# Gates laid out gate by gate in PSUM, row copies built from f16 digits, two HD buffers, and side work moved to other steps

### Which function is being tuned?

```python
x = x + involution(ln_c(x))              # 7x7, weights made per pixel from conv1, batch norm, relu, conv2
t = tokens(x)                            # (4, 3136, 64)
t = t + experts(ln_t(t))                 # 16 experts of 64 -> 128 -> 64, the best two by softmax are mixed
x = from_tokens(t)
x = x + conv3x3(ln_c(x))                 # the low-rank weights sum to one 3x3 kernel
t = tokens(x)
def step(h, c, z):                       # z: one layer-normed token of each image
    i = sigmoid(z @ U_i + b_i + h @ V_i)
    g = tanh(z @ U_c + b_c + h @ V_c)
    o = sigmoid(z @ U_o + b_o + h @ V_o)
    c = h * c + i * g                    # h takes the forget gate's place
    h = o * tanh(c)
    return h, c
t = t + scan(step, ln_t(t))
return from_tokens(t)
```

### What was edited?

- The gates of a PSUM bank are laid out (gate, batch, column) in place of (column, batch, gate). A prefill product now writes 112 neighbouring words, where it wrote every third; a step's gate product writes 4 words that are 28 apart, where they were 3 apart, and ScalarE reads them so.
- GpSimd makes the two f16 digits of the normed rows (XD2, XD4: two products and two subtractions of 128x112 more a row). TensorE duplicates them with four f16 products per tile in place of two f32 ones; ScalarE writes XS and X4S with one copy of 128 partitions each in place of two of 64; VectorE's two subtractions go, and XH and X4H with them.
- SEL, DP, BX and ONEH have 128 partitions in place of 64 or 33; the new ones hold zeros in SEL and BX.
- HD has two buffers, and the product that makes it waits for the expert output products of two groups before, not of one.
- Side work stands in other slots: the spread products of the norm (RSB) in two slots of four f32 half products each, the mask DM in three, the convolution's products, the prefills, the duplicates and the expert outputs elsewhere, and the prefills of the next first half ahead of the expert outputs within a slot. Two waits for the output copy have left VectorE's step for its side work.

```diff
-MEAN_AT, XC_AT, SQ_AT, VAR_AT, VE_AT, RSB_AT, RSC_AT = (0, 1), (1, 2), 3, (4, 5), 6, 10, 11
+MEAN_AT, XC_AT, SQ_AT, VAR_AT, VE_AT, RSB_AT, RSC_AT = (0, 1), (1, 2), 3, (4, 5), 6, (10, 11), 12
...
-EX0, EXP = 11, 5
+EX0, EXP = 12, 5
...
-W3_AT = [(s + 7, s + 8) for s in H1_AT[:-1]] + [(H1_AT[-1] + 5, H1_AT[-1] + 6)]
+W3_AT = [(s + 8, s + 9) for s in H1_AT[:-1]] + [(H1_AT[-1] + 5, H1_AT[-1] + 6)]
...
-CONV_AT = [2, 6, 8, 8, 20, 25, 30, 35, 49]
-LOGIT_AT, LG_AT, MAX_AT, IDX_AT, NM_AT, TANH_AT, PW_AT = 15, 17, 22, 27, 23, 26, 28
-IXF_AT, DM_AT, DT_AT, DP_AT, DPLO_AT = 3, (4, 5), 9, 10, 11
-DUP_AT, XS_AT, XSLO_AT = 50, 51, 52
-DUPX_AT, XH4_AT, XL4_AT = (40, 45), 46, 47
-OUT3_AT, OUT2_AT = 53, 54
+CONV_AT = [2, 6, 7, 14, 19, 24, 29, 34, 39]
+LOGIT_AT, LG_AT, MAX_AT, IDX_AT, NM_AT, TANH_AT, PW_AT = 16, 18, 23, 28, 24, 27, 29
+GAT_AT, IXF_AT, DM_AT, DT_AT, DP_AT, DPLO_AT = 0, 3, ((4, 5), (6, 8)), 9, 10, 11
+DUPX_AT, X4_AT = 44, 47
+DUP_AT, XS_AT = 54, 55
+OUT3_AT, OUT2_AT = 54, 55
+OUT_FREE_AT = (13, 48)
 PRODUCTS = 3 + 2 * 3
-PRE1_AT = {3: (0, 1, 2), 6: (3, 4), 7: (5, 6, 7, 8)}
-PRE0_AT = {51: (0, 1), 52: (2, 3), 53: (4, 5, 6, 7), 54: (8,)}
+PRE1_AT = {3: (0, 1, 2, 3, 4), 6: (5, 6, 7, 8)}
+PRE0_AT = {51: (0, 1, 2), 52: (3, 4), 53: (5, 6), 54: (7, 8)}
...
+        XD2 = sb("XD2", [128, 2, TOK], F16)
+        XD4 = sb("XD4", [128, 2, TOK], F16)
...
-        SEL = sb("SEL", [64, 2, E, HID], F16)
-        DP = sb("DP", [64, TOK], F16)
+        SEL = sb("SEL", [128, 2, E, HID], F16)
+        DP = sb("DP", [128, TOK], F16)
...
-        gates = [g[:, 0:HALF * B * 3].rearrange("z (t b k) -> z t b k", b=B, k=3) for g in GATES]
+        gates = [g[:, 0:HALF * B * 3].rearrange("z (k b t) -> z t b k", b=B, k=3) for g in GATES]
...
+            for k, (xd, xn) in enumerate(((XD2, XN2), (XD4, XN4))):
+                s = 2 * k + 1
+                pool.tensor_tensor(xd[:, 0].rearrange("z (q w) -> z q w", q=Q), XC[:, s], RSB[:, s], ALU.mult).then_inc(xd_step, 1)
...
+            for xd, xn in ((XD2, XN2), (XD4, XN4)):
+                pool.tensor_tensor(xd[:, 1], xn[:, :], xd[:, 0], ALU.subtract).then_inc(xd_step, 1)
...
-                    pool.wait_ge(w3_done, 1 + NG * j + k)
-                    pool.tensor_tensor(HD[:, :, :, :].rearrange("z e p n -> z (e p n)"), VV[:, :], DBS[:, :],
+                    pool.wait_ge(w3_done, NG * j + k)
+                    pool.tensor_tensor(HD[:, k % 2].rearrange("z e p n -> z (e p n)"), VV[:, :], DBS[:, :],
                                        ALU.mult).then_inc(hd_done, 1)
...
-                act.activation(XS[0:64, :], H1B[0:64, 0:2 * TOK], ACT.Copy).then_inc(xhi_done, 1)
-                act.activation(XH[64:128, :], H1B[64:128, 0:2 * TOK], ACT.Copy).then_inc(xhi_done, 1)
+                act.activation(XS[:, :], H1B[:, 0:2 * TOK], ACT.Copy).then_inc(xs_done, 1)
...
-            if t == XSLO_AT:
-                dve.wait_ge(xhi_done, 1 + 2 * j + 2)
-                dve.tensor_tensor(XS[64:128, :], H1B[64:128, 0:2 * TOK], XH[64:128, :], ALU.subtract).then_inc(xslo_done, 1)
...
             if k < 3:
-                return pe.matmul(gates[c].rearrange("z t b k -> z (t b) k")[:, :, SLOT[k]],
-                                 BX[:, k].rearrange("z m c -> z (m c)"), ONEH[:, :], start=(k == 0), stop=False,
-                                 skip_group_check=True)
+                return pe.matmul(GATES[c][:, SLOT[k] * TOK:(SLOT[k] + 1) * TOK], BX[:, k].rearrange("z m c -> z (m c)"),
+                                 ONEH[:, :], start=(k == 0), stop=False, skip_group_check=True)
...
+        def duplicate(pe, bank, xd):
+
+            for p in range(2):
+                for d in range(2):
+                    last = pe.matmul(bank[:, p * TOK:(p + 1) * TOK], IDUP[:, d, p, :], xd[:, d, :],
+                                     start=(p == 0 and d == 0), stop=(d == 1), skip_group_check=True)
+            return last
...
-            if t == RSB_AT:
-                pe.wait_ge(rs_step, 1 + RSN * j + 3)
-                pe.wait_ge(dbs_done, 1 + NG * j)
-                spread_rs(pe, 0, 4).then_inc(rsb_done, 1)
+            for k in range(2):
+                if t == RSB_AT[k]:
+                    if k == 0:
+                        pe.wait_ge(rs_step, 1 + RSN * j + 3)
+                        pe.wait_ge(dbs_done, 1 + NG * j)
+                    last = spread_rs(pe, 2 * k, 2 * k + 2)
+                    if k == 1:
+                        last.then_inc(rsb_done, 1)
```

More of the change, by code:

```diff
@@ L95, in build_program @@
         XN4 = sb("XN4", [128, TOK])
+        XD2 = sb("XD2", [128, 2, TOK], F16)
+        XD4 = sb("XD4", [128, 2, TOK], F16)
         X4S = sb("X4S", [128, 2 * TOK], F16)
-        X4H = sb("X4H", [128, 2 * TOK], F16)
         RES2A = sb("RES2A", [128, Q, W])
@@ L131, in build_program @@
         GBB = sb("GBB", [TOK, 2, E])
-        SEL = sb("SEL", [64, 2, E, HID], F16)
-        DP = sb("DP", [64, TOK], F16)
+        SEL = sb("SEL", [128, 2, E, HID], F16)
+        DP = sb("DP", [128, TOK], F16)
         DH = sb("DH", [2 * E, TOK], F16)
         XS = sb("XS", [128, 2 * TOK], F16)
-        XH = sb("XH", [128, 2 * TOK], F16)
         LG = sb("LG", [TOK, 2, E])
@@ L149, in build_program @@
         DBS = sb("DBS", [128, EG * 2 * TOK])
-        HD = sb("HD", [128, EG, 2, TOK])
+        HD = sb("HD", [128, 2, EG, 2, TOK])
         S1 = sb("S1", [LR, C, 9])
@@ L164, in build_program @@
         BH = sb("BH", [33, 3, C], F16)
-        BX = sb("BX", [33, 3, 2, C], F16)
-        ONEH = sb("ONEH", [33, TOK], F16)
+        BX = sb("BX", [128, 3, 2, C], F16)
+        ONEH = sb("ONEH", [128, TOK], F16)
         VF = sb("VF", [128, 3, C])
@@ L179, in build_program @@
         ID = sb("ID", [128, 128])
-        IDUP = sb("IDUP", [128, 2, 128])
+        IDUP = sb("IDUP", [128, 2, 2, 128], F16)
         MEAN = sb("MEAN", [128, 128])
@@ L205, in sems @@
             return [sem(n) for n in names.split()]
-        (ld_x, ld_rest, ld_w, ld_inv, ld_exp, set_pool, set_dve, set_pe, setup_step, mean_set, rep_set, wc_set, h_set,
+        (ld_x, ld_rest, ld_w, ld_inv, ld_exp, set_pool, set_act, set_dve, set_pe, setup_step, mean_set, rep_set, wc_set, h_set,
          wm_hi, wm_lo, lead_mean, lead_xc, lead_sq, lead_var, lead_ve, lead_rs, lead_rsb, lead_rsc, lead_xn) = sems(
-            "ld_x ld_rest ld_w ld_inv ld_exp set_pool set_dve set_pe setup_step mean_set rep_set wc_set h_set "
+            "ld_x ld_rest ld_w ld_inv ld_exp set_pool set_act set_dve set_pe setup_step mean_set rep_set wc_set h_set "
             "wm_hi wm_lo lead_mean lead_xc lead_sq lead_var lead_ve lead_rs lead_rsb lead_rsc lead_xn")
-        (mean_done, xc_done, sq_done, var_done, ve_done, rs_step, rsb_done, rsc_done, xn_done, xn4_done, cp_ready, cp_step) = \
+        (mean_done, xc_done, sq_done, var_done, ve_done, rs_step, rsb_done, rsc_done, xn_done, xn4_done, xd_step, cp_ready, cp_step) = \
             norm_sems = sems(
-            "mean_done xc_done sq_done var_done ve_done rs_step rsb_done rsc_done xn_done xn4_done cp_ready cp_step")
+            "mean_done xc_done sq_done var_done ve_done rs_step rsb_done rsc_done xn_done xn4_done xd_step cp_ready cp_step")
         (conv1_done, relu_done, redlo_done, tapa_done, cpa_done, tapd_done, prod_done, acc_step, slot1_done) = inv_sems = sems(
@@ L219, in build_program @@
         (logit_done, gat_ready, gat_step, nm_done, tanh_done, pw_done, ixf_done, dm_done, dT_done, dp_step, dup_done,
-         xhi_done, xslo_done) = gate_sems = sems(
+         xs_done) = gate_sems = sems(
             "logit_done gat_ready gat_step nm_done tanh_done pw_done ixf_done dm_done dT_done dp_step dup_done "
-            "xhi_done xslo_done")
+            "xs_done")
         (h1_done, si_done, h2_done, v_done, db_done, dbs_done, hd_done, w3_done) = expert_sems = sems(
@@ L228, in build_program @@
             "conv_done slot3_done slot2_done res4a_done res4_done")
-        (dupx_done, xh4_done, xl4_done, pre0_done, pre1_done, gates_done, step_in, o1_done, cell_done,
+        (dupx_done, x4_done, pre0_done, pre1_done, gates_done, step_in, o1_done, cell_done,
          t_done, rec_done, hd1_done, hd2_done, h_done, ocopy_done, oadd_done, ostored) = lstm_sems = sems(
-            "dupx_done xh4_done xl4_done pre0_done pre1_done gates_done step_in o1_done cell_done "
+            "dupx_done x4_done pre0_done pre1_done gates_done step_in o1_done cell_done "
             "t_done rec_done hd1_done hd2_done h_done ocopy_done oadd_done ostored")
@@ L241, in build_program @@
                     db_done: E_SKIP * NG, dbs_done: E_SKIP * NG, hd_done: E_SKIP * NG, w3_done: E_SKIP * NG,
-                    conv_done: C_SKIP, slot3_done: C_SKIP, dupx_done: C_SKIP, xh4_done: C_SKIP * 2, xl4_done: C_SKIP,
+                    conv_done: C_SKIP, slot3_done: C_SKIP, dupx_done: C_SKIP, x4_done: C_SKIP,
                     pre0_done: C_SKIP}
@@ L319, in build_program @@
         CPN = 4
+        XDN = 4
         ACN = 3 * NT + 1
@@ L361, in pool_row @@
```

(117 more changed lines are left out.)

### What does the profiler show before the change?

How to read it: one execution, slowest core, us unless ns; L and a number is a source line. 1 busy time by engine, 2 the same in 40 slices (tenths; PEclk the granted TensorE clock), 3 DMA queues, 4 the chain that set the end, 5 groups by cost and what they waited for, 6 DMA issues and landing times.

```text
span 4421.2 us, 135024 instructions
## 1 busy us (share of the span) xinstructions
PE 3836.1 (87%) x35548; PEld 2545.7 (58%) x35548; DVE 3506.1 (79%) x21887; ACT 2680.5 (61%) x11804; POOL 2154.4 (49%) x2998
## 2 busy tenths in 40 slices
PE   3678898989898989898989898989898988888887
PEld 2455555555556555555555555555555555655555
DVE  3338888888888888888888888888888888887777
ACT  1336666666666666666666666666666666665555
POOL 6665454545454545454545454545454545452222
PEclk9765555555555555555555555555555555555555
DMA  4000000000000000000000000000000000000000
GB/s 67 1 1 1 1 1 1 1 1 1 1 1 1 1 1 1 1 1 1 1 1 1 1 1 1 1 1 1 1 1 1 1 1 1 1 1 2 1 1 1
DMA packets 44542, 11.08 MB, mean 3 GB/s; under 512 B 39913, under 2 KB 44010, under 8 KB 44490
## 3 DMA queue, kind: packets, MB, share of 16 engines
q1 hardware_dynamic: 42378, 10.05, 1.3%
q10 hardware_dynamic: 2112, 0.46, 0.1%
HBM read 7.29 MB, written 3.21 MB: 2 GB/s over the span
## 4 chain that ended last, share of the span: by engine, by line
PE 48%; DVE 21%; ACT 19%; issue 8%; POOL 4%; DVEq 0%; POOLq 0%; SPq 0%; DMA 0%; ACTq 0%
PE GATES L1041 20%; ACT O L561 10%; DVE HR L719 9%; ACT G L558 8%; DVE O L712 8%; PE YB L892 6%; PE DB L988 4%; PE YB L995 4%; PE TAPB L879 4%; PE DB L873 3%; POOL HD L396 2%; PE H1B L907 1%; PE H2B L907 1%; PE GATES L1021 1%; PE TAPB L1004 1%
## 5 line engine op out<-in xcount | busy, mean ns | idle before, releaser
L558 ACT ACTIVATE G<-GATES 128x12 f32<-128x12 f32 x3136 | 564.8, 180 | 1335.9 <-PE GATES L1041 1282.5
L1041 PEld LDWEIGHTS GATES<-HR,VN 128*128 128x128 f16 x9408 | 522.1, 110 | 1337.1 <-DVE HR L719 1309.2
L1041 PE MATMUL GATES<-HR,VN 128*128 128x4 f16 x9408 | 770.3, 176 | 431.2 <-DVE HR L719 384.9
L707 DVE TENSOR_TENSOR_SCAN CT<-G,CT 128x16 f32<-128x16 f32 x3136 | 611.7, 195 | 374.8 <-ACT G L558 329.8
L396 POOL TENSOR_TENSOR HD<-VV,DBS 128x448 f32<-128x448 f32 x480 | 542.2, 1130 | 458.5 <-ACT DBS L550 304.2
L561 ACT ACTIVATE O<-G 128x16 f32<-128x16 f32 x3136 | 689.7, 220 | 99.3
L1041 PE MATMUL GATES<-H,VW 128*128 128x4 f16 x9408 | 707.3, 169 | 0.0
L712 DVE RECIPROCAL O<-O 128x4 f32<-128x4 f32 x3136 | 567.5, 181 | 168.4 <-ACT O L561 0.4
L892 PE MATMUL YB<-HD,W 128*64 128x112 f32 x3840 | 607.8, 416 | 32.9 <-POOL HD L396 27.3
L719 DVE TENSOR_TENSOR_SCAN HR<-O,CT 128x20 f16<-128x20 f32 x3136 | 615.1, 196 | 23.5 <-ACT CT L564 9.1
L389 POOL TENSOR_TENSOR PA<-PA,XN 128x336 f32<-128x336 f32 x392 | 328.3, 837 | 605.4 <-ACT PA L515 605.4
(11 more groups left out here) (204 smaller groups left out, 5749.9 us busy)
## 6 DMA issues: line engine op xcount, KB each, us to landing
out_dram<-OUT SPq DMA_DIRECT2D x112, 28.0 KB, 2.0
X<-in_x_dram SPq DMA_DIRECT2D x4, 672.0 KB, 12.0
STG<-in_L_ffn_w_dram SPq DMA_DIRECT2D x4, 512.0 KB, 7.4
U<-in_L_conv_U2s_dram SPq DMA_DIRECT2D x1, 972.0 KB
W<-in_L_ffn_w_dram SPq DMA_DIRECT2D x1, 512.0 KB, 9.0
X<-in_x_dram ACTq DMA_DIRECT2D x4, 112.0 KB, 3.1
S<-in_L_conv_S1s_dram SPq DMA_DIRECT2D x1, 108.0 KB
S<-in_L_conv_S2s_dram SPq DMA_DIRECT2D x1, 108.0 KB
```

The lines of the kernel that those rows point to most:

```text
L558: act.activation(G4[:, :, 1:4], gates[c][:, w, :, :], ACT.Tanh, scale=1 / GSCALE).then_inc(step_in, 1)
L707: dve.tensor_tensor_scan(CELL.rearrange("z b k -> z (b k)"), G4[:, :, :].rearrange("z b k -> z (b k)"), ADD4.rearrange("z b k -> z (b k)") ...
L1041: last = pe.matmul(gates[c][:, w, :, SLOT[g]], wt[:, g].rearrange("z m c -> z (m c)"), digit, start=False, stop=True, skip_group_check=True)
```

### How long did it take before?

| | before |
|---|---|
| median of 3 runs | 4425.8 us (4422.89 to 4427.94) |
| the profiled execution | 4422.99 us |
| its span | 4421.2 us |
| TensorE busy | 3836.1 us (87%) |
| VectorE busy | 3506.1 us (79%) |
| ScalarE busy | 2680.5 us (61%) |
| GpSimd busy | 2154.4 us (49%) |
| chain of waits, shares | TensorE 48%, VectorE 21%, ScalarE 19%, issue 8%, GpSimd 4% |

### Faster or slower?

| | before | after |
|---|---|---|
| median | 4425.17 us (4 runs, 4422.89 to 4427.94) | 4322.76 us (4 runs, 4322.32 to 4324.95) |
| span of the profiled execution | 4421.2 us | 4321.4 us |
| one row pass in the middle | 73.00 us | 71.17 us |
| TensorE, VectorE busy | 3836.1, 3506.1 us | 3665.2, 3478.2 us |
| ScalarE, GpSimd busy | 2680.5, 2154.4 us | 2648.4, 2246.4 us |

A forecast was written before the change was run, and what follows sets the result against it. It took the recurrence's latency loop as the bound, with only overrunning side work to be had: terms of 1.7 us a pass over 56 passes, 95 us, gave 4426 - 95 = 4331 us, 8 in 10 between 4290 and 4385.

The forecast's parts named there:

- The bound: Recurrence loop, 56 steps of 1.26 us: a row pass could take 70.3 us, takes 73.0; only 2.7 can be had.
- the granted clock: TensorE's clock, 0.50 or the 1.2 GHz level before, was expected to stay there.
- The spread: Eight half products holding TensorE 2.00 us: split over two slots, about 0.75 of 0.88 us lost a pass comes back.
- The prefills ahead of the wait: Row's end: prefills put ahead of the expert output fill its wait for GpSimd, about 0.48 us a pass.
- The mask and the rest: Mask instructions spread thinner, about 0.2 us; VectorE's subtractions, doubled convolution slot and faster prefills, 0.3 more, an estimate.
- The expert cycle of five slots keeps its load: Expert cycle in the row pass: its load was to stay, with no gain in the sum.
- The way to the other side: Gates 28 words apart: 35 ns more a step would lose 110 us, ending at 4441 us; slower given 0.08.
- GpSimd's four new instructions a row: They were to fall into GpSimd's idle half, as it was busy 36.94 of 73 us.

### Why was the prediction right in its time, and where it missed?

A row pass is cut into 56 slots, one for each step of the recurrence, and the other work, the side work, is assigned to slots.

**The main cause.** The change is 102.4 us faster (4425.2 to 4322.8), and most of it comes from two things that TensorE's side work did to the recurrence loop. The eight half products that spread the norm's factors held TensorE for 2.00 us in one slot of a 1.26 us loop; with nothing but them split over two slots the kernel before took 4376.5 us beside 4423.9, 47 us. With the expert spread and bias products on 128 rows as well, in place of 64 and 33, it took 4343.0 us, 34 more. In the traces, the weight load behind four of these products started 0.48 us after the first of them where they had 64 rows, and after 0.25 us where they had 128. The last 20 us belong to the remaining parts together, and they are a balance. From that kernel of 4343.0 us to the changed one, the recurrence got 31 us shorter and its first step came 12 us later. Put back one by one in the changed kernel, the prefills' order was worth 11 us, the gates' layout 9 and the row copies 9, while the new slots of the expert cycle cost some 20.

**The bound.** The prediction took the loop of 56 steps of 1.26 us for what sets the row pass, and the 2.7 us above it as all that could be had. (Its 70.3 us come from the 2.51 us of two undisturbed steps in the trace; 56 times the rounded 1.26 would be 70.6, and leave 2.4.) That held: the row pass went from 73.00 to 71.17 us, the step stayed, and the granted clock stayed at 0.50, the 1.2 GHz level. But the bound looks at row passes with steps in them alone. The passes ahead of the first step became 5.3 us longer.

**The spread, 0.75 us a pass forecast.** Right and somewhat more: the two steps around it went from 3.39 to 2.54 us, 0.85, and the split alone gave 47 us, 0.85 a pass.

**The prefills ahead of the wait, 0.48 forecast.** The traces show about that between the two kernels: three steps around the wait took 4.36 us before (gate products at 2433.22 and 2437.58) and 3.87 after. But several parts of the change share it. With the order alone put back the loss was 11 us, 0.20 a pass, because with neighbouring words written two prefills take 0.30 us in place of 0.48; and in the kernel before nothing but the 128 rows already took 0.13 us off there.

**The mask and the rest, 0.2 and 0.3 forecast.** The mask's gain came and went: counted from slot 0, the gate products of slot 6 stand at 7.64 us in place of 7.81, but those of slot 10 at 12.97 in place of 12.89, as the last mask instruction, now in slot 8, holds up the step before the product that reads it. Of the rest, the faster prefills were worth 9 us, 0.16 a pass. The row copies, put back in slots that had room, made the row pass 0.28 us longer, 71.45 in place of 71.17, and the recurrence 18 us; but its first step came 10.9 us earlier without GpSimd's part of them, so that 9 us were left. In the kernel before, VectorE's two subtractions for the copies took 0.40 us each. The step with the one for X4S took 2506.59 - 2505.18 = 1.41 us from one read of the gates to the next, where an undisturbed one takes 1.26.

**The step that failed: "The expert cycle of five slots keeps its load", and with it rows and slots left out of the sum.** The 128 rows were given no term at all, yet they were worth 33 us in the kernel before and 46 in the changed one. The cycle's length did stay nearly the same, 6.34 us before and 6.37 after, but not because nothing happened: with 128 rows alone it fell to 6.28, and the new places of the expert outputs and the convolution's products took 0.09 back, in four cycles of a pass, so some 20 us in all (an estimate from these lengths). The rows also gave time outside the cycle, where the bias products stand. The forecast of 95 us came near the 102 because errors of opposite sign met. Some 34 us of the rows were missing, and all terms but the spread's, together about 1 us a pass or 55 us, gave only the 20 us that are left of the change after the spread and the rows: the mask's gain was lost again, the prefills' order was worth 11 us and not 27, the new slots of the cycle cost some 20, and GpSimd's instructions for the row copies cost 11 ahead of the first step. The time was right and its make-up was not; that it came so near is in part luck.

**The way to the other side.** Gates 28 words apart were the feared cost, 35 ns a step. ScalarE's read went from 180 to 182 ns, and with the old layout back in the changed kernel it took 181 ns and the kernel was slower, 4331.9 us. The prediction also took GpSimd's four new instructions a row for free, as they fall into its idle half. They took 0.40 to 0.42 us each, and GpSimd's busy time rose by 92 us. In the row passes with steps in them none stands in the chain of waits of the pass that was read. In the six passes ahead they do stand there, and with the old row copies the first step came 10.9 us earlier (320.1 in place of 331.0 us).

**What undoing does not show.** The parts undone one at a time sum to 44 + 46 + 11 + 9 + 9 = 119 us with the row copies in roomy slots, and to over 220 with them in crowded ones. A part put back into a schedule that has been filled without it can cost more than it had brought: the rows gave 33 us in the kernel before and cost 46 when taken from the changed one. The spread gave 47 and cost 44.

What stays open: how the last 20 us divide exactly, and how the rows' gain divides between the spread products (64 rows before) and the bias products (33), which were only changed together. The second HD buffer, the moved waits for the output copy and the new slots of mask, convolution and expert outputs weren't tried alone. In the traces the piece of HD in the chain at the row's end is there in both kernels, 1.13 us long.

### What carries over to other kernels?

Where a latency loop shares an engine with side work, read the chain of waits for the slots in which two steps stand further apart than an undisturbed one, and price the change by those gaps and not by busy time: here 0.85 us of 73 at one place was nearly half of the gain. When small products differ in their number of rows, look at when the next weight load starts; padding 64 rows with zeros to 128 cost nothing and won 33 us. And price a part by adding it to the old kernel as well as by taking it from the new one, since a placing alone was worth 103 us of a supposed 112. Last, look at the passes before the loop starts as well: GpSimd's digits were hidden behind the loop and cost 11 us ahead of it.

### What did the runs show of the hardware?

- Four f16 products of 112 columns took 0.55 us on 64 and on 128 rows alike, but the 128-row weight load behind them started 0.48 us after the first of them in the one case and 0.25 us in the other. In this full loop that was worth 33 to 46 us of 4400. The page TensorEngine Tiling (Array Packing) of the Trainium skill, Key Properties, has the rule that a change of tiling mode drains TensorE. These two starts, 0.23 us apart, agree with it.
- The weight load of 128 columns behind products of 64 columns also waits: in the row pass that was read, the load queue of the kernel before stood idle for 0.28 us there in each of seven cycles, and with 128 rows it still did.

```profile
2486.07 0.64 PE L892 MATMUL YB<-HD,W 128*64 128x112 f32 x4
2486.64 0.31 PEld L988 LDWEIGHTS DB<-DP,SEL 64*128 64x128 f16 x4 [0.28 <-issue]
```

- A product of 112 columns that writes every third word of PSUM took 0.19 us in the chain, one that writes neighbouring words 0.10.
